# Engine and queue orders of an adaLN block laid out anew: masked attention product, then 32 experts

## The diff under test

Orders of the stage before the expert loop are laid out anew on all engines and on the sync queue. On that queue the mask is loaded in four pieces, two before and two behind the second pair of x; b2 comes earlier; expert 0 is loaded ahead of the broadcasts of sb and cb; the reloads of slots 2 to 7 come one behind each of the first six h2 stores, where three came ahead of the first store and three behind the first three. The rows of pair 1 are kept in `y_more` and no longer in the part of `bc` that takes the broadcast of sb, and the queue's wait on `ht_lo_done` is gone. The bound on ga is computed on GpSimd by five operations in place of four on VectorE. TensorE does attention(0) before the transposes of pair 1, and from tile 3 on attention(n) comes one place earlier against `transposes2` and `logits`. ScalarE's and VectorE's orders follow.

```diff
-        pair_rows = [norm[:], bc[:, SB, 0:2, :].rearrange("p b d -> p (b d)"), norm[:],
+        pair_rows = [norm[:], y_more[:, 1:3, :].rearrange("p b d -> p (b d)"), norm[:],
                      bc[:, GB, 0:2, :].rearrange("p b d -> p (b d)")]
...
+            def load_mask(c):
+                sp.dma_start(g[:, c, :], maskt[:, c * D:(c + 1) * D]).then_inc(mask_landed[c], 16)
+
             load_x(0)
             sp.dma_start(cst[:], consts).then_inc(consts_landed, 16)
+            sp.dma_start(b2_raw, b2.rearrange("(a n) -> a n", a=1).broadcast_to([2 * QUAD, D])
+                         ).then_inc(b2_landed, 16)
             load_unit(2)
             load_unit(3)
-            sp.dma_start(g[:], maskt.rearrange("p (c n) -> p c n", c=NC)).then_inc(mask_landed, 16)
+            load_mask(0)
+            load_mask(1)
             load_x(1)
-            sp.dma_start(b2_raw, b2.rearrange("(a n) -> a n", a=1).broadcast_to([2 * QUAD, D])
-                         ).then_inc(b2_landed, 16)
+            load_mask(2)
+            load_mask(3)
...
-            sp.wait_ge(ht_lo_done, 2)
+            sp.wait_ge(lo_ready, 2 * SPLIT)
+            load_expert(0, 0)
             for b0, b1 in ((0, 1), (1, NB)):
                 for n in (SB, CB):
                     sp.wait_ge(mod_stored[n], 16)
                     broadcast_row(sp, n, b0, b1)
             load_unit(FIRST - 1)
-            sp.wait_ge(lo_ready, 2 * SPLIT)
-            load_expert(0, 0)
             load_expert(1, 1)
-            reload(2, ROW_SA)
-            reload(3, ROW_CA)
-            reload(4, ROW[GA])
             for n in range(NT):
                 store_h2(n)
-                if n < 3:
-                    u = 5 + n
-                    reload(u, {5: ROW[SB], 6: ROW[CB], 7: ROW[GB]}[u])
+                if n < 6:
+                    u = 2 + n
+                    reload(u, (ROW_SA, ROW_CA, ROW[GA], ROW[SB], ROW[CB], ROW[GB])[n])
...
# ScalarE
+            a.wait_ge(b2_landed, 16)
+            s.copy(b2_rows[:], b2_raw).then_inc(b2_hi_done, 1)
             norm_rows(0)
...
-            modulate(1)
-            pair_cast(1)
-            norm_rows(4)
-            norm_rows(5)
             gelu(0)
             read_row(ROW[SB], row_of[SB])
             read_row_plus_1(ROW[CB], row_of[CB])
+            norm_rows(4)
+            norm_rows(5)
+            modulate(1)
+            pair_cast(1)
             gelu(1)
+            squares(0)
             modulate(2)
             pair_cast(2)
-            squares(0)
+            gelu(2)
+            squares(1)
...
# VectorE
-            bound_gain(GA, 0)
             first_stats(2)
-            ht_lo_part(1)
             add_attn(0)
             first_stats(3)
+            ht_lo_part(1)
             add_attn(1)
+            scale_rows(0)
             ht_lo_part(2)
-            scale_rows(0)
...
# GpSimd
+            def bound_ga():
+                p.wait_ge(m_read, ROW[GA] + 1)
+                row = row_of[GA]
+                link(q7.tensor_scalar(mod_tmp[:, 0, :], row, 0.0, 2.0, ALU.is_ge, ALU.mult))
+                link(q7.tensor_scalar(mod_tmp[:, 0, :], mod_tmp[:, 0, :], -1.0, None, ALU.add))
+                link(q7.tensor_tensor(mod_tmp[:, 1, :], mod_tmp[:, 0, :], row, ALU.mult))
+                link(q7.tensor_scalar(mod_tmp[:, 1, :], mod_tmp[:, 1, :], 0.25, None, ALU.max))
+                q7.tensor_tensor(row, mod_tmp[:, 1, :], mod_tmp[:, 0, :], ALU.mult).then_inc(gains_ready, 1)
+
             first_rstd(0)
             first_rstd(1)
+            bound_ga()
             p.wait_ge(gains_ready, 1)
             store_row(p, GA)
...
# TensorE
             mod_row(4, ROW[GA])
-            transposes(2)
-            transposes(3)
             attention(0)
             mod_row(5, ROW[SB])
             mod_row(6, ROW[CB])
+            transposes(2)
+            transposes(3)
             attention(1)
             transposes(4)
             transposes(5)
             attention(2)
-            transposes2(0)
-            attention(3)
             transposes(6)
             transposes(7)
+            attention(3)
+            transposes2(0)
+            attention(4)
             transposes2(1)
             pe.wait_ge(params_landed, 16)
             logits(0)
-            attention(4)
             mod_row(7, ROW[GB])
+            attention(5)
             transposes2(2)
             logits(1)
-            attention(5)
+            attention(6)
             transposes2(3)
             logits(2)
-            attention(6)
+            attention(7)
             transposes2(4)
             logits(3)
-            attention(7)
             transposes2(5)
```

More of the change, by code:

```diff
@@ L220, in adaln_moe @@
         b2_ready = sem("b2_ready")
-        mask_landed = sem("mask_landed")
+        mask_landed = [sem(f"mask_landed{c}") for c in range(NC)]
         h2_written = [sem(f"h2_written{s}") for s in range(2)]
@@ L537, in _ @@
             attn_cast(0)
+            attn_cast(1)
             read_col(COL_SA, 0)
             read_col(COL_CA, 1)
-            attn_cast(1)
             modulate(0)
@@ L543, in _ @@
             pair_cast(0)
+            read_row(ROW[GA], row_of[GA])
             attn_cast(3)
-            a.wait_ge(b2_landed, 16)
-            s.copy(b2_rows[:], b2_raw).then_inc(b2_hi_done, 1)
-            read_row(ROW[GA], row_of[GA])
             norm_rows(2)
             norm_rows(3)
-            modulate(1)
-            pair_cast(1)
-            norm_rows(4)
-            norm_rows(5)
             gelu(0)
@@ L556, in _ @@
             read_row_plus_1(ROW[CB], row_of[CB])
+            norm_rows(4)
+            norm_rows(5)
+            modulate(1)
+            pair_cast(1)
             gelu(1)
+            squares(0)
             modulate(2)
             pair_cast(2)
-            squares(0)
+            gelu(2)
+            squares(1)
             norm_rows(6)
             norm_rows(7)
-            gelu(2)
-            squares(1)
             gelu(3)
+            squares(2)
             copy_h2t(0)
@@ L568, in _ @@
             pair_cast(3)
-            squares(2)
             gelu(4)
+            squares(3)
             copy_h2t(1)
-            squares(3)
             read_row(ROW[GB], row_of[GB])
             gelu(5)
+            squares(4)
             copy_h2t(2)
-            squares(4)
             gelu(6)
+            squares(5)
             copy_h2t(3)
-            squares(5)
             gelu(7)
+            squares(6)
             copy_h2t(4)
-            squares(6)
+            squares(7)
             copy_h2t(5)
-            squares(7)
             expert_hi(0, 0, 0)
@@ L694, in mask_attn @@
                 v.wait_ge(attn_done, c + 1)
+                v.wait_ge(mask_landed[c], 16)
                 if c >= 2:
@@ L803, in _ @@
                             ).then_inc(b2_ready, 1)
-            v.wait_ge(mask_landed, 16)
+            v.wait_ge(b2_hi_done, 1)
+            d.tensor_tensor(b2_rows[QUAD:, :], b2_raw[QUAD:, :], b2_rows[QUAD:, :].bitcast(F32), ALU.subtract
+                            ).then_inc(b2_ready, 1)
             mask_attn(0)
@@ L807, in _ @@
             attn_lo_part(0)
+            first_stats(1)
             mask_attn(2)
             attn_lo_part(1)
-            first_stats(1)
             mask_attn(3)
@@ L814, in _ @@
             attn_lo_part(3)
-            v.wait_ge(b2_hi_done, 1)
-            d.tensor_tensor(b2_rows[QUAD:, :], b2_raw[QUAD:, :], b2_rows[QUAD:, :].bitcast(F32), ALU.subtract
-                            ).then_inc(b2_ready, 1)
-            bound_gain(GA, 0)
             first_stats(2)
-            ht_lo_part(1)
             add_attn(0)
             first_stats(3)
+            ht_lo_part(1)
             add_attn(1)
+            scale_rows(0)
             ht_lo_part(2)
-            scale_rows(0)
             add_attn(2)
@@ L831, in _ @@
             add_attn(4)
+            scale_rows(3)
             pick(0)
-            scale_rows(3)
+            add_attn(5)
+            scale_rows(4)
             pick(1)
-            add_attn(5)
             pick_hot(0)
-            scale_rows(4)
-            pick(2)
             add_attn(6)
             scale_rows(5)
+            pick(2)
+            add_attn(7)
+            scale_rows(6)
             pick(3)
-            add_attn(7)
             pick_hot(1)
-            scale_rows(6)
+            scale_rows(7)
             pick(4)
-            scale_rows(7)
             pick(5)
```

## The computation

```python
mod = (_silu(L0_c) @ L0_wmod).reshape(L0_c.shape[0], 6, 1, -1)
sa, ca, ga, sb, cb, gb = ...          # each (4, 1, 512)
ga = (2 * (ga >= 0) - 1) * jnp.maximum(jnp.abs(ga), 0.25)     # gb likewise
h = _layernorm(x) * (1 + ca) + sa     # x: (4, 256, 512) float32
attn = jnp.einsum('ds,td->st', w1, w2) * sparse_mask
x = x + ga * gelu(jnp.einsum('bds,st->bdt', h, attn) + b2)
h = _layernorm(x) * (1 + cb) + sb
# top 2 of 32 experts for each of 1024 tokens, softmax of their logits as weights
x = x + gb * sum_e combine[:, e] * (h @ W[e].T + b[e])
```

## The kernel as it stood

| | |
|---|---|
| time before, median of 3 runs | 267.83 us (267.37 to 268.48) |
| the profiled execution | 266.66 us, span 264.7 us |
| mean granted TensorE clock | 0.845 |
| busy: TensorE, VectorE, ScalarE, GpSimd | 191.0, 178.6, 146.1, 125.0 us |
| chain that ended last, by engine | TensorE 56%, DMA 20%, VectorE 12%, issue 6% |
| chain, longest DMA item | stores `h_rows<-h`, 7% |
| read from and written to HBM | 60.34 MB, 10.75 MB |

### Its profile

How to read it: one execution, slowest core, us unless ns; L and a number is a source line. 1 busy time by engine, 2 the same in 40 slices (tenths; PEclk the granted TensorE clock), 3 DMA queues, 4 the chain that set the end, 5 groups by cost and what they waited for, 6 DMA issues and landing times.

```text
span 264.7 us, 3532 instructions
## 1 busy us (share of the span) xinstructions
PE 191.0 (72%) x1042; PEld 139.2 (53%) x1042; DVE 178.6 (67%) x277; ACT 146.1 (55%) x228; POOL 125.0 (47%) x131
## 2 busy tenths in 40 slices
PE   0698499098059967774999999999999999940000
PEld 0587477076056746653667767677676776710000
DVE  0827916341271777676479979889898898825993
ACT  3427558518002245311689989899898998602510
POOL 0020542401000313238786878788797572762671
PEclk9999779779856996555899999999999999995555
DMA  5999941699990115507989999999998631029932
GB/s 157 398 400 339 368 155 59 253 417 425 414 373 4 40 40 182 228 2 262 319 280 358 359 341 361 369 352 350 372 366 327 256 132 38 23 70 360 372 136 81
DMA packets 20155, 67.08 MB, mean 253 GB/s; under 512 B 3565, under 2 KB 4077, under 8 KB 15789
## 3 DMA queue, kind: packets, MB, share of 16 engines
q1 hardware_dynamic: 15416, 56.22, 57.4%
q0 software_dynamic: 4400, 9.52, 10.8%
q10 hardware_dynamic: 324, 1.18, 1.4%
HBM read 60.34 MB, written 10.75 MB: 269 GB/s over the span
## 4 chain that ended last, share of the span: by engine, by line
PE 56%; DMA 20%; DVE 12%; issue 6%; ACT 3%; POOL 1%; SPq 1%; POOLq 0%; DVEq 0%; ACTq 0%
PE ps_m L1156 11%; PE ps_m L1154 11%; PE ps_m L1155 11%; DMA h_rows<-h 7%; PE ps_t L1336 4%; PE ps_t L1231 4%; PE ps_t L1218 3%; DMA raw<-y_rows 2%; DMA bc<-mod_rows 2%; PE ps_y L1353 2%; DMA attn_hi<-h_rows,slot_at 2%; DMA raw<-in_w2t 2%; DMA mod_rows<-bc 2%; DVE raw L985 2%; PE ps_y L1154 1%
## 5 line engine op out<-in xcount | busy, mean ns | idle before, releaser
L682 DVE TENSOR_TENSOR w_lo<-raw,w_hi 128x1024 fp32r<-128x1024 f32 x56 | 70.8, 1285 | 13.5 <-ACT w_hi L452 13.4
L452 ACT CAST w_hi<-raw 128x1024 fp32r<-128x1024 f32 x56 | 57.2, 1052 | 6.7 <-DMA raw<-in_w 2.9
L1154 PE MATMUL ps_m<-w_hi,ht_hi 128*96 128x512 f32 x128 | 52.4, 409 | 0.0
L1156 PE MATMUL ps_m<-w_hi,ht_lo 128*96 128x512 f32 x128 | 50.7, 396 | 0.0
L1155 PE MATMUL ps_m<-w_lo,ht_hi 128*96 128x512 f32 x128 | 50.6, 395 | 0.0
L1156 PEld LDWEIGHTS ps_m<-w_hi,ht_lo 128*96 128x96 f32 x128 | 20.9, 163 | 8.9
L1154 PEld LDWEIGHTS ps_m<-w_hi,ht_hi 128*96 128x96 f32 x128 | 21.0, 164 | 6.9
L1155 PEld LDWEIGHTS ps_m<-w_lo,ht_hi 128*96 128x96 f32 x128 | 21.0, 164 | 6.7
L500 ACT ACTIVATE act<-ps_y 128x512 f32<-128x512 f32 x8 | 4.8, 594 | 35.0 <-PE ps_y L1202 35.0
L889 DVE TENSOR_TENSOR ht_lo<-ps_t,ht_hi 128x384 fp32r<-128x384 f32 x32 | 17.6, 551 | 6.9 <-ACT ht_hi L605 4.3
L1211 PE MATMUL ps_t<-cst,h 128*128 128x128 f32 x32 | 6.7, 345 | 21.0 <-DVE top_at L751 14.4
(11 more groups left out here) (156 smaller groups left out, 413.2 us busy)
## 6 DMA issues: line engine op xcount, KB each, us to landing
raw<-in_wexp SPq DMA_DIRECT2D x26, 1024.0 KB, 13.7
raw<-in_wmod SPq DMA_DIRECT2D x6, 1024.0 KB, 13.4
bc<-in_wexp SPq DMA_DIRECT2D x6, 1024.0 KB, 11.0
raw<-y_rows SPq DMA_DIRECT2D x8, 512.0 KB, 7.8
xs<-in_x SPq DMA_DIRECT2D x4, 512.0 KB, 13.6
h_rows<-h SPq DMA_DIRECT2D x8, 256.0 KB, 2.6
out<-xs SPq DMA_DIRECT2D x8, 256.0 KB, 2.3
bc<-mod_rows SPq DMA_DIRECT2D x2, 768.0 KB, 8.8
```

What stands on the lines that cost most here:

```text
L452: s.copy(w_hi[:, u % 2, c, :], slot3(slot)[:, c, :]).then_inc(hi_ready, 1)
L682: d.tensor_tensor(w_lo[:, j % 2, c, :], slot3(slot)[:, c, :], w_hi[:, j % 2, c, :].bitcast(F32), ALU.subtract).then_inc(lo_ready, 1)
L1154: t_.matmul(out_, l_hi(c), r_hi(c), start=(c == 0), stop=False)
L1156: ins = t_.matmul(out_, l_lo(c), r_hi(c), start=False, stop=(c == NC - 1 and not more))
```

## Measured

The edit saved 6.1% of the run time.

| | before | after |
|---|---|---|
| time, median (lowest to highest) | 267.6 us (265.93 to 268.48) | 252.18 us (249.27 to 253.3) |
| ratio, 95% interval | | 0.9394, 0.9296 to 0.9493 |
| the profiled execution | 266.66 us, span 264.7 us | 251.85 us, span 249.9 us |
| mean granted TensorE clock | 0.845 | 0.864 |
| from the first gather to the end of the span | 147.6 us | 147.6 us |

The ratio is one of means and leaves out the run of 253.3 us, which lies more than 1.5% above the fastest. The kernel is 15.4 us faster by the medians. In the profiled executions all of it comes from the stage ahead of the first gather: the gather begins at 102.34 us instead of 117.09, 14.75 us sooner, and the spans differ by 14.8.

What follows compares the result with a forecast made beforehand. It took VectorE to be held by the first h2 store, late behind seven megabytes in the sync queue. Sum: 267.8 - 15 (tile 2) - 5 (to attention(7)) + 2.5 (behind it) = 250 us, 80% between 244 and 259.

Steps and rivals of the forecast that it cites:

- The main cause: Sync queue before the first h2 store: seven megabytes in front make it land late, holding VectorE until 71.23 us.
- Tile 2 free near 56 us, 15 us sooner: VectorE's wait for the half of h2 that tile 2 needs: ends near 56 us instead of 71.
- 7.5 us for the three reloads: Sync queue before the first h2 store: experts 2 to 4, 3 MB at 418 GB/s, out of the way.
- 2.5 for expert 0: Sync queue: expert 0 before the broadcasts, in the quiet time of the row store, gains 2.5 us more.
- 4 for the earlier rows: Rows of sb and cb read and broadcast without waiting for the second pair's low part, some 4 us earlier.
- About 5 us saved from there to the end of attention(7): TensorE: attention(5) no longer behind tiles 2 and 1's transposes and logits; about 5 of 23.5 us go.
- 2 to 3 us given back behind attention(7): Before the first gather: one more pair of transposes and logits behind attention(7) costs 2 to 3 us.
- The mask and the earlier attention(0) gain a little, the bound on GpSimd gives it back: Up to 40 us: mask in pieces and earlier attention(0) gain a microsecond or two, ga's slower bound returns it.
- The expert loop keeps its length: Expert loop: starts earlier and keeps its length.
- The way to a slower end: Stores each behind a 1 MB load, TensorE at lower clock, late experts meeting gathers: about 270 us; chance of slower 0.03.

Runs made afterwards that it cites:

- late lists: Kernel before with the changed queue part, plus the engines' lists from attention(2), gelu(1) and add_attn(1) on as in the kernel after; 257.98 us, ratio 0.9648.

## Afterwards

### Why the prediction was right, and where its steps were off

The prediction was 250 us and the measured time is 252.2. **The main cause**, as forecast, is that the backlog of the sync queue no longer stands in front of the first h2 store. In the kernel before, VectorE stood still for 10.5 us because a buffer of h2 wasn't free: its store, issued at 53.20 us, landed 17.9 us later, behind experts that nobody needed yet. With nothing changed but the place of the 1 MB reloads in the queue, three of which no longer came ahead of that store, it landed after 10.3 us and the kernel took 260.5 us instead of 267.5. With everything changed but the queue's part behind the first loads, the stall stayed whole and only 1.6 us were gained (265.9). The Trainium skill, "DMA: Bandwidth & Descriptors", section "Queues, rings and completion order", says that on each DMA engine the descriptors of a queue (the pieces that a transfer is cut into) are consumed in ring order; the trace agrees, 3 MB less ahead made the store land 7.6 us sooner.

The rest needs the queue and the engines' lists together. The new lists, with the mask and the bound, gave 1.6 us with the old queue and 10.0 us with the new one (262.2 to 252.2). Two things that the traces show explain it, at least in part. With the old queue the broadcasts of sb and cb wait for the low part of pair 1, which the new lists have ready only at 44.2 us (36.6 before): rows that were stored at 34.5 us were broadcast at 44.2 all the same. And the stall hid the lateness of tile 2's statistics: with the reloads alone moved, the store had landed at 64.3 us but tile 2 began at 65.65, after squares that stood behind gelu(3), a copy, modulate(3) and a cast on ScalarE.

Point by point:

- *Tile 2 free near 56 us, 15 us sooner.* This step failed in size: 60.95 us, 10.3 us sooner. Its terms were 7.5 us for the three reloads, 2.5 for expert 0 and 4 for the earlier rows; they add up to 14, so 1 us of the 15 stood on no term. Measured, the first store was issued 3.3 us earlier (49.87 for 53.20), where 4 were forecast, and took 9.2 us less to land (8.7 for 17.9), where 7.5 and 2.5 make 10. It landed 12.5 us earlier, at 58.6 us. What the step put at nothing is the wait beyond the store, 2.4 us where it was 0.1: the squares of tile 2 stood on ScalarE behind gelu(3), which waits for attention(3) until 58.1 us. Expert 0 ahead of the broadcasts did not bring its 2.5 us: with the queue's part changed and the lists as before, the store took 1.7 us less to land than with the reloads alone moved, but the broadcast took 7.8 us instead of the 6.5 before, and that kernel (262.2 us) was 1.7 us slower than the one with the reloads alone (260.5).
- *About 5 us saved from there to the end of attention(7).* Right in kind, too small: this stretch went from 24.0 to 16.4 us, 7.5 us less. Attention(5) now comes before tile 2's transposes, and the squares of a tile stand right behind the gelu of the next one. With the queue's part as changed, the late lists alone took it from 23.0 to 18.2 us.
- *2 to 3 us given back behind attention(7).* Measured 3.1 us: 21.9 us became 25.0. TensorE is busy 16.4 us of that stretch instead of 14.2, 2.2 us more. The lower level is no difference between the two kernels: in both most of the stretch runs at the lower level, granted clock 0.50 (1.2 GHz), from 83 us on here and from 101 us on before, after gaps of up to 3.1 us in which TensorE waits for VectorE's picks.
- *The mask and the earlier attention(0) gain a little, the bound on GpSimd gives it back.* The gain was given back, but mostly by something else. Attention(0) ended at 33.1 us instead of 37.2, 4 us sooner. Add_attn(0), which also needs the broadcast of ga, began on VectorE at 40.99 us instead of 41.55, 0.6 us sooner. The bound took 3.5 us on GpSimd for 1.15 on VectorE, but it began 1.7 us earlier, and the store of the row of ga came only 0.6 us later (32.08 for 31.46). Its broadcast then took 5.5 us, with expert 0 issued at 35.99 us and the broadcasts of sb and cb from 37.04 us on. With the same lists and the same bound but the old order of the queue, the sync queue issued nothing behind its two row stores until 44.24 us, the broadcast took 3.6 us and add_attn(0) began at 39.25 us. So by the traces the bound costs about 0.6 us there and the queue's new order 1.7 us. VectorE idled 9.8 us for that broadcast, and since the low part of pair 1 stands behind add_attn(0) in its list, TensorE idled 4.6 us and began attention(2) at the lower level. The parts weren't tried one by one: no run had the bound back on VectorE, or expert 0 back behind the broadcasts with all else as changed.
- *The expert loop keeps its length.* Right in the two profiled executions: 147.6 us from the first gather to the end, before and after. In those of the six other kernels it was 146.9 to 149.9 us, so such a match within 0.1 us is in part luck.
- *The way to a slower end*, that every store waits behind a 1 MB load, TensorE idles and late expert loads run into the gathers, didn't come about: between 60 and 70 us TensorE is busy 9.70 us of ten and DMA moves 235 GB/s.

Sum by the marks: 10.3 + 7.5 - 3.1 = 14.7 us, where 15 + 5 - 2.5 = 17.5 was forecast. The first term was too large by 4.7 us, the second too small by 2.5; that they partly cancel is luck and makes the total look better than its parts.

### What to carry to other kernels

Read what stands ahead of a small store in its queue, not only how long the store takes: the bytes ahead over the rate estimate its delay. In the kernel before, 3 MB at 418 GB/s is 7.5 us, and 7.6 was measured; in the changed kernel the same 3 MB cost 5.7 us. When a stall of that kind is removed, look beneath it for the next limit, in the lists of the engines that feed the same tile; reordering those lists was worth little while the stall stood (1.6 us) and much once it was gone (10.0 us). A load put into a gap of the queue isn't free if a transfer that somebody waits for is under way beside it or is issued before it is through, even on another engine's queue: the broadcast of ga over GpSimd's queue took 5.5 us instead of 3.6.

### What the runs showed of the hardware

GpSimd needed 3.5 us for five small chained operations that VectorE does in four and 1.15 us. Timeline of GpSimd of the kernel after:

```profile
28.29 1.14 POOL L1040 TENSOR_SCALAR act<-bc 128x128 f32<-128x128 f32 x1 [1.47 <-ACT bc L458]
29.51 0.55 POOL L1041 TENSOR_SCALAR act<-act 128x128 f32<-128x128 f32 x1
30.14 0.46 POOL L1042 TENSOR_TENSOR act<-act,bc 128x128 f32<-128x128 f32 x1
30.69 0.53 POOL L1043 TENSOR_SCALAR act<-act 128x128 f32<-128x128 f32 x1
31.30 0.46 POOL L1044 TENSOR_TENSOR bc<-act 128x128 f32<-128x128 f32 x1
```

VectorE's TENSOR_SCALAR of the same 128x128 took 0.23 us in the kernel before; with one input GpSimd took 0.53 to 1.14 us, more than with two (0.46). The Trainium skill, "GPSIMD Engine Reference", section "Engine selection", has elementwise operations of two inputs about twice as slow on GpSimd and those of one input roughly at line rate; for two inputs the trace is near that (0.46 us against 0.29 of VectorE's SCALAR_TENSOR_TENSOR of the same size, which does one operation more); for one input the measurement differs here, and it decides.

TensorE's two levels show in the spacing of the 512-column matmuls of attention(2) in the chain of the kernel after:

```profile
48.12 0.43 PE ps_y L1165
48.55 0.37 PE ps_y L1166
48.92 0.23 PE ps_y L1167
```

The matmuls are 0.43 us apart at the lower level (1.2 GHz), after the 4.6 us of idling, and 0.23 at the upper (2.4 GHz); the clock rises in the middle line. The Trainium skill, "TensorE: Matmul & The Clock Gate", Part 1, gives 426.7 and 215.7 ns for such matmuls; the trace agrees with the first, and has some 15 ns more for the second.
